# Two of fourteen pieces of x summed by ScalarE in the three lone steps of a vision layer

**Profile.** The page is one execution under the profiler, slowest core; times in us unless marked ns, Lnnn a source line. Parts: engine busy times, 40 slices in busy tenths (PEclk is TensorE's granted clock), DMA queues, the critical chain, the costliest instruction groups (busy, mean ns, idle before and its releaser), DMA issues.

```text
span 1330.2 us, 26707 instructions
## 1 busy us (share of the span) xinstructions
PE 1215.7 (91%) x7299; PEld 1078.7 (81%) x7299; DVE 952.5 (72%) x3405; ACT 596.0 (45%) x1127; POOL 600.7 (45%) x485
## 2 busy tenths in 40 slices
PE   4778666999999999999999999999999999999986
PEld 3766555888888888888888888888888888889875
DVE  6799998787878787878787878787856333333443
ACT  0212223454545454545454545454545444444554
POOL 0004425626464646464636463636373653333432
PEclk9985566999999999999999999999999999999998
DMA  8688888687878787878787878797644754444554
GB/s 299 261 282 302 294 298 275 213 258 238 250 237 252 237 252 234 254 231 259 233 257 229 261 229 260 225 265 223 164 123 79 225 116 96 93 104 87 122 128 108
DMA packets 126504, 284.41 MB, mean 214 GB/s; under 512 B 24773, under 2 KB 70454, under 8 KB 126454
## 3 DMA queue, kind: packets, MB, share of 16 engines
q1 hardware_dynamic: 83350, 242.56, 54.2%
q0 software_dynamic: 43104, 41.25, 18.6%
HBM read 228.79 MB, written 54.95 MB: 213 GB/s over the span
## 4 chain that ended last, share of the span: by engine, by line
PE 55%; DVE 33%; issue 7%; ACT 2%; DMA 1%; SPq 1%; DVEq 0%; POOLq 0%; ACTq 0%; POOL 0%
PE ps L982 21%; PE ps L951 17%; DVE red L1057 12%; PE ps L791 5%; PE ps L898 3%; DVE stats L1185 2%; DVE w1l L1317 2%; PE ps L887 2%; PE ps L877 2%; PE ps L865 1%; PE ps L855 1%; DVE topi L1194 1%; PE ps L980 1%; DMA w1r<-L_ffn_w 1%; PE ps L1012 1%
## 5 line engine op out<-in xcount | busy, mean ns | idle before, releaser
L622 POOL DMA_INDIRECT result<-ys,ridx x210 | 335.9, 1600 | 436.1 <-ACT ys L749 254.2
L982 PE MATMUL ps<-w2a,hid 128*128 x2520 | 450.7, 327 | 1.8 <-ACT hid L716 1.8
L982 PEld LDWEIGHTS ps<-w2a,hid 128*128 128x128 f32 x2520 | 413.1, 190 | 12.5 <-issue 2.6
L611 POOL DMA_INDIRECT rows_d<-rows,sloti x256 | 252.9, 988 | 258.2 <-issue 204.6
L1057 DVE TENSOR_REDUCE red<-xbuf 128x21 f32<-128x672 f32 x448 | 358.7, 839 | 8.4 <-DMA xbuf<-x 7.4
L716 ACT ACTIVATE hid<-ps,b1s 128x512 f32<-128x512 f32 (+1 forms) x344 | 222.9, 654 | 269.4 <-PE ps L951 214.8
L951 PE MATMUL ps<-xh,w1h 128*128 128x512 f32 (+1 forms) x344 | 155.7, 453 | 20.4 <-POOL w1l L634 9.3
L1294 DVE TENSOR_TENSOR xl<-ps,xh 128x512 fp32r<-128x512 f32 (+1 forms) x58 | 37.0, 638 | 170.9 <-ACT xh L735 170.9
L1317 DVE TENSOR_TENSOR w1l<-w1r,w1h 128x768 fp32r<-128x768 f32 x114 | 108.2, 954 | 45.0 <-ACT w1h L728 44.8
L951 PE MATMUL ps<-xh,w1l 128*128 128x512 f32 (+1 forms) x344 | 130.2, 378 | 0.0
L951 PE MATMUL ps<-xl,w1h 128*128 128x512 f32 (+1 forms) x344 | 130.1, 378 | 0.0
(11 more groups left out here) (165 smaller groups left out, 1566.9 us busy)
## 6 DMA issues: line engine op xcount, KB each, us to landing
xbuf<-x SPq DMA_DIRECT2D x224, 672.0 KB, 6.9
w1r<-L_ffn_w SPq DMA_DIRECT2D x118, 384.0 KB, 4.7
xr<-rows_d SPq DMA_DIRECT2D x48, 402.0 KB, 3.2
result<-h1s SPq DMA_DIRECT2D x32, 294.0 KB
w2a<-L_ffn_w SPq DMA_DIRECT2D x8, 576.0 KB, 7.4
rows_d<-rows,sloti POOLq DMA_INDIRECT x256
rows_d<-pad SPq DMA_DIRECT2D x9, 402.0 KB, 4.8
result<-ys,ridx POOLq DMA_INDIRECT x210, 5.0
```

Source lines behind the costliest of these rows:

```text
L611: pool.indirect_dma_start(rows_d, bass.IndirectOffsetOnAxis(ap=sloti[:, k * NT + t:k * NT + t + 1], axis=0), rows[:, t, :], None).then_inc ...
L622: pool.indirect_dma_start(out, bass.IndirectOffsetOnAxis(ap=ridx[:, b, n:n + 1], axis=0), ys[:, b, n, :], None, compute_op=ALU.add).then_i ...
L982: last = mm(yout(g, b, n), hid[:, m % 3, cols], w, start=False, stop=m == MC - 1 and n % 2 == 1)
```

**Old kernel.**

| what | value |
|---|---|
| median of 3 runs | 1332.67 us |
| profiled execution | 1331.99 us |
| its span | 1330.2 us |
| mean granted clock of TensorE | 0.952 |
| PE busy | 1215.7 us, 91% |
| VectorE (DVE) busy | 952.5 us, 72% |
| ScalarE (ACT) busy | 596.0 us, 45% |
| sums L1057, all steps | 448 x 839 ns, 358.7 us |
| chain that ended last | PE 55%, DVE 33%, issue 7% |

**Reference program.**

```python
pooled = x.reshape(Bb, Cc, n, K, n, K).sum(axis=(3, 5))          # K = 16, n = 14
h = jnp.einsum('bcij,ce->bije', pooled, channel_weights)         # 196 tokens of 192
h = h + attention(layernorm(h))       # 12 heads, weights 1 + qk + qk^2/2, relu, normalised
# experts: top 2 of 8, each 192 -> 768 -> 192 with gelu, weighted and added
h = h + experts(layernorm(h))
```

**Patch.** In the lone steps the four parts of chunks 6 and 13 are no longer summed by VectorE. ScalarE sums them in 12 pieces (U.0 to U.11) of 7 sums each; a sum is a copy of 32 numbers onto themselves with the accumulator as an output. Pieces 0 to 5 are of chunk 6, and 6 to 11 of chunk 13. SyncE asks for the next chunk of slot 6 after pieces 5 and 11. The order of a lone step is new; the other steps keep theirs.

```diff
-STEP_ALONE = """S3 P P P P P P P P P P P P P P P P S4 S5 P P S6.0 S6.1 P S6.2 P S6.3 S7.0 P P S7.1 P P S8.0 P S8.1 P S8.2 P P S8.3
-    T1 S10 T2 R V.0 V.1 S11 V.2 V.3 S9 Q0 Q1 Q2 Q3""".split()
+STEP_ALONE = """S3 P P P P P P P P P P P P P P P U.0 U.1 S4 U.2 U.3 S5 U.4 U.5 U.6 U.7 U.8 S6.0 S6.1 P S6.2 P S6.3 S7.0 U.9 P P S7.1 U.10
+    P S8.0 P S8.1 U.11 P S8.2 P S8.3 P T1 S10 T2 R V.0 V.1 S11 V.2 V.3 S9 Q0 Q1 Q2 Q3""".split()
...
+BY_ACT = [p for p in range(PARTS) if p // HALVES % XSLOTS == XSLOTS - 1]
+LONE = PRO - 1
+PIECES = 12
...
@@ SyncE
+            def some_sums(s, q):
+                n = (q + 1) // (PIECES // 2)
+                if (q + 1) % (PIECES // 2) == 0:
+                    k = n * XSLOTS + XSLOTS - 1
+                    sp.wait_ge(s_pooled2, s * PIECES + q + 1)
                     load_chunk(s + 1 + k // CHUNKS, k % CHUNKS)
...
@@ ScalarE
+            def some_sums(s, q):
+
+                k = XSLOTS - 1 + XSLOTS * (q // (PIECES // 2))
+                o = q % (PIECES // 2)
+                if q == 0:
+                    act.wait_ge(s_mix, s + 1)
+                if o == 0:
+                    act.wait_ge(d_x[k % XSLOTS], (s + 1) * (16 * CHUNKS // XSLOTS) + 16 * (k // XSLOTS) + 16)
+                flat = xbuf[:, k % XSLOTS].rearrange("p h n w -> p (h n) w")
+                lo, hi = o * HALVES * SUMS // (PIECES // 2), (o + 1) * HALVES * SUMS // (PIECES // 2)
+                for n in range(lo, hi):
+                    c = k * HALVES * SUMS + n
+                    last = nc.scalar.activation(flat[:, n], flat[:, n], ACT.Copy, accum_out=red[:, c:c + 1])
+                last.then_inc(s_pooled2, 1)
...
@@ TensorE, S1: the mixing of the next step's sums
+                    pe.wait_ge(s_pooled, pooled_to(s, lone[0]))
+                    if lone[0]:
+                        pe.wait_ge(s_pooled2, s * PIECES)
```

More of the change, by code:

```diff
@@ L176 @@
 PARTS = CHUNKS * HALVES
+BY_ACT = [p for p in range(PARTS) if p // HALVES % XSLOTS == XSLOTS - 1]
+LONE = PRO - 1
+PIECES = 12
 LOW_BY_DVE = (0, 1, 2)
-assert STEP_ALONE.count("P") == sum(o.count("P") for o in ORDER) == LAST.count("P") == PARTS
+assert STEP_ALONE.count("P") + len(BY_ACT) == sum(o.count("P") for o in ORDER) == LAST.count("P") == PARTS
 def vit_layer(nc, x, cw, w_qkv, w_proj, b_proj, router, w1, b1, w2, b2, consts, padids, out):
@@ L334, in vit_layer @@
         s_pooled = sem("pooled")
+        s_pooled2 = sem("pooled_by_act")
         s_mix = sem("mix_ready")
@@ L368, in vit_layer @@
         at_end = [False]
-        rank_bank = [2]
+        rank_bank, lone = [2], [False]
         def groups(j):
@@ L392, in vit_layer, with pooled_to @@
         now = [0, -1]
+        def pooled_to(s, alone):
+            return s * (PARTS - len(BY_ACT)) + PARTS if alone else s * PARTS + PARTS - LONE * len(BY_ACT)
         def loads_to(ahead, each):
@@ L404, in tiles_do @@
             part = 0
-            rank_bank[0] = 2 if with_tiles or last else 6
+            lone[0] = not with_tiles and not last
+            parts = [p for p in range(PARTS) if not (lone[0] and p in BY_ACT)]
+            rank_bank[0] = 6 if lone[0] else 2
             lists = [LAST if last else STEP_ALONE]
@@ L418, in tiles_do @@
                         if with_step and pooling and "P" in handlers:
-                            handlers["P"](s, part)
+                            handlers["P"](s, parts[part])
                         part += 1
@@ L501, in P @@
                 if p % HALVES == HALVES - 1 and (k < CHUNKS or steps_left[0]):
-                    sp.wait_ge(s_pooled, s * PARTS + PARTS + p + 1)
+                    sp.wait_ge(s_pooled, pooled_to(s, lone[0]) + (1 + p - sum(q < p for q in BY_ACT) if lone[0] else p + 1))
+                    load_chunk(s + 1 + k // CHUNKS, k % CHUNKS)
+            def some_sums(s, q):
[3 more added lines that the diff above has]
+                    sp.wait_ge(s_pooled2, s * PIECES + q + 1)
                     load_chunk(s + 1 + k // CHUNKS, k % CHUNKS)
@@ L553, in G4 @@
                     load_w1(j, j, first=True)
-            handlers = {"P": P, "L": L, "J": J, "S10": S10, "G4": G4}
+            handlers = {"P": P, "U": some_sums, "L": L, "J": J, "S10": S10, "G4": G4}
             for s in range(PRO):
@@ L777, in _ @@
                     S4(0)
-            schedule(act, {"S3": later(S3), "S4": later(S4), "S5": S5, "S7": S7, "S8": S8, "V": V, "M": M, "W": W,
+            def some_sums(s, q):
[11 more added lines that the diff above has]
+                last.then_inc(s_pooled2, 1)
+            schedule(act, {"U": some_sums, "S3": later(S3), "S4": later(S4), "S5": S5, "S7": S7, "S8": S8, "V": V, "M": M, "W": W,
                            "X": X, "Y": Y, "G1": G1, "G2": G2, "G3": G3})
@@ L849, in S1 @@
             def S1(s):
-                pe.wait_ge(s_pooled, s * PARTS + PARTS)
+                if isinstance(s, int) and s == 0:
+                    pe.wait_ge(s_pooled, PARTS)
+                else:
+                    pe.wait_ge(s_pooled, pooled_to(s, lone[0]))
+                    if lone[0]:
+                        pe.wait_ge(s_pooled2, s * PIECES)
                 for hf in range(2):
```

**Effect.** Slower: a run takes 1.5% more time than it did.

The kernel after takes 1352.09 us, the median of 8 runs (1351.18 to 1353.90), beside 1332.03 us for the kernel before (8 runs, 1330.21 to 1335.80). The ratio is 1.015, with a 95% interval of 1.0138 to 1.0162: the kernel is 20.06 us slower. In the profiled executions the span went from 1330.2 to 1350.4 us.

A forecast was written before the change was run, and what follows sets the result against it. A loop between engines, not one engine alone, was taken to bound a lone step. Per step 16.7 - 6.5 - 1.5 + 1, less 1.5, gave about 8 to 9 us, about 27 for three: 1360 us, between 1342 and 1387.

The forecast's parts named there:

- the main mechanism: In a lone step, the second chunk shares the first one's slot, so ScalarE waits 6.9 us for it, holding up attA.
- 16.7 us of sums and waiting between the copies of us and attA: On ScalarE after us: 3.9 us of sums, 6.9 us of waiting in piece 6, 5.9 us of sums.
- 6.5 that were free there: ScalarE's idle time ahead of attA in a lone step before the change, 6.53 us, taken off the added time.
- 1.5 of slack behind attA: TensorE's S8 matmuls need attA; copy done at 120.8, matmuls at 122.58, so about 1.5 us of delay is free.
- 1 lost earlier: The first four pieces, ahead of gws and us on ScalarE, nearly fit its idle time, costing about 1 us.
- 1.5 that VectorE gains: Four of 28 sums leave VectorE, 3.06 us per step; 1.5 us credited, since TensorE then sets the pace.
- A load of 6.9 us: Time from issue to landing of chunk 13, asked for only when piece 5 is done: 6.9 us.
- 0.28 us for one sum: Estimated time of each ScalarE accumulating copy of 32 elements, 3.9 us for two pieces, from a tanh of 0.21 us.
- The forecast way to a faster kernel: Sums at 0.1 us, reload under 3 us: five pieces fit ScalarE's idle time, giving 1328 us; chance of faster 0.06.

**Why the prediction was right, and where its terms were off.**

The main cause of the measured 20.06 us is the reload of one slot of xbuf in the middle of ScalarE's sums. Both chunks that ScalarE sums lie in slot 6, so the second can be asked for only when the first is done, and ScalarE waited for it three times, 21.1 us in all, with the copy of attA behind it in order. With the second chunk taken from another slot, and the same 84 sums per step on ScalarE, the kernel took 1329.18 us, 0.9983 of the time before (0.9974 to 0.9993).

The prediction said 1360 us, between 1342 and 1387. The direction, the main mechanism and the place where it acts were right; the sum was 7.3 us too large in 27.3. Its terms for one step were 16.7 us of sums and waiting between the copies of us and attA, less 6.5 that were free there, less 1.5 of slack behind attA, plus 1 lost earlier, less 1.5 that VectorE gains. They make 8.2 us, or 24.6 for three steps; the 27 was rounded up, which is 2.7 of the 7.3 us. The terms were off both ways, and part of the agreement is luck. In the second lone step 15.5 - 6.5 - 1.1 = 7.9 us was measured for the first three, nothing for the other two, and the step became 7.89 us longer.

- *A load of 6.9 us, the median of the whole kernel, between ScalarE's two chunks.* Measured 6.1, 7.9 and 7.1 us, a mean of 7.0. This fit is partly luck: with 72 of the 84 sums of a step left out and the one slot kept, the chunk was asked for 2.6 us earlier behind gws, and the three waits grew from 21.1 to 28.7 us in a run 3.34 us above that kernel's median of 1338.87. The DMA engines ran at 409 to 415 GB/s in the second of them. The time from issue to landing is that of a shared transfer, and a median over the whole kernel says little of the moment. On the rate, the Trainium skill ("DMA: Bandwidth & Descriptors", "Specifications") gives 435 GB/s as the ceiling of the fabric. The measured 415 GB/s stay just below it.
- *0.28 us for one sum, from the tanh of 8 columns (0.21 us).* This is the term that was mis-sized. A sum is a copy of 216 ns and an accumulator read of 189 ns, but they overlap, and sums follow one another every 0.21 us. In the second lone step two pieces of 7 sums took 3.1 us, not 3.9, and three took 4.5 us, not 5.9. Together with the wait of 7.9 us the series from the copy of us to attA was 15.5 us (120.06 to 135.52), not 16.7. The Trainium skill ("ScalarE: Activation LUTs", "What ACT_TABLE_LOAD costs") gives 186 ns + 0.833 ns per element for an activation with immediate scale and bias, by which 32 elements take an estimated 213 ns, and says that back-to-back ones overlap by about 93 ns. The trace agrees, with 216 ns, the read starting 0.12 to 0.14 us behind the start of the copy, and the next copy 0.09 us behind the start of the read.
- *About 1 us lost by the four pieces of sums ahead of the copy of us.* Nothing was lost there in the second lone step. The pieces fit: gws still waited 0.20 us for TensorE and us 1.06 us, and us came 4.88 us after gws, where it had come 4.87 us after it. This again is the price of the sum.
- *1.5 us of slack between attA and the first projection matmuls, which read it.* It was 1.1 us. In the second lone step these matmuls started 2.27 us behind the start of the first attA copy before the change (120.31 to 122.58), and start 1.20 us behind it now (135.52 to 136.72). What waits first for the copy are four turnings of TensorE that write the bank that it empties; they started 0.05 us after it ended. So attA was 8.83 us later behind gws, the projection 7.76 us, the last copy of h1s 7.68 us, and the whole step 7.89 us longer.
- *VectorE's four sums fewer, worth 1.5 us per step of the 3.06 us they take.* This step of the prediction did not hold. In the kernel as changed none of it is seen ahead of attA: that copy waited for ScalarE's series alone, while VectorE stood still for TensorE, 1.73 us ahead of the division and 7.53 us ahead of attB. With the reload and 72 of 84 sums per step out of the way, the kernel took 1326.99 us, 4.48 us under the one before. This looks like 1.5 us for each of three steps, but in the traces the three lone steps became only 1.98 us shorter together, 0.66 us each, and the rest lies behind them, where its cause stays open. Ahead of the projection the gains were 1.20, 0.12 and 0.39 us, where about 1 us per step had been expected.

The forecast way to a faster kernel, a sum at 0.1 us and a reload under 3 us, was far from what was measured, 0.21 us and 7.0 us. What gave a slightly faster kernel, by 2.29 us, was to have no reload there at all.

**What to carry to other kernels.**

When work moves to an engine that is often idle, look at what its data waits for as well as at its busy time: two chunks that share a buffer slot are a load latency apart for whoever reads them, and an engine in strict order carries that wait to every copy behind it. Give a helper engine chunks that lie in different slots and were asked for early. And price the gain by the wait that ends last where the engine is relieved: of 3.06 us taken from VectorE in a step, the traces of the kernels with two slots show 0.32 us in the lone steps with all of ScalarE's sums, and 0.66 us with 12 of 84. Last, a median that fits the total can hide where the time went; compare the stretches of the traces before a gain is put down to a stage.

**What the runs showed of the hardware that was not expected.**

An accumulating copy of ScalarE is cheap for what it does. A sum of 32 columns is two instructions, 216 and 189 ns long, and still one starts every 0.21 us, so that 84 of them take 17.7 us in a step. With the second chunk taken from another slot, all 252 cost the kernel 2.19 us (1329.18 us) over the 36 that are left when a piece makes one sum in place of seven (1326.99 us); 1.01 us of it lies within the three lone steps of the traces.

A reload that is asked for 2.6 us earlier can land only 0.4 us earlier. With one sum in place of seven per piece and the one slot kept, it came 16.3 us behind gws in place of 16.7 in the second lone step. In the third, where the wait was 10.4 us in place of 7.1, it came later behind gws than in the kernel after (16.6 us in place of 15.8). In the trace of that kernel the sixteen DMA engines were busy for 98% of the first of these waits and all through the other two, and the chunks landed in the order in which they were asked for. Even before the change, the chunk asked for at 116.14 us landed at 127.07, 10.9 us later, where the median of the whole kernel was 6.9.
